# Attention over image tokens: the value projection moves behind the exponentials' product

## The chip, the cores and the metric

The kernel runs on one core of a Trainium2 chip. The metric is the device time of one execution in microseconds (us). TensorE (PE) multiplies matrices, VectorE (DVE), ScalarE (ACT) and GpSimd (POOL) work element by element, and SyncE (SP) issues most of the transfers. Each engine runs its own instructions in their written order, and semaphores tie the engines to one another.

## The reference, cut to what matters

```python
qkv = einsum('oc,bchw->bohw', w_in, x) + b_in          # x: 32 x 256 x 32 x 32
q, k, v = split(qkv, 3, axis=1)
scores = einsum('bchw,bcHW->bhwHW', q, k) / sqrt(256)  # per image 1024 x 1024
h = einsum('bhwHW,bcHW->bchw', softmax(scores), v)
out = einsum('oc,bchw->bohw', w_out, h) + b_out + x
```

There are 32 images (batches of one) of 1024 tokens with 256 channels each, in float32.

## The kernel before, in words

**Algebra.** The query and key weights are multiplied once into one matrix A, so that the scores of an image are x^T A x plus a bias for each key (`sk`); what depends on the query alone cancels in the softmax. In the same way w_out and the value weights are one matrix `wv` of 256 x 256. The kernel projects x to `g` = A x and to `v` = (w_out w_v) x in token-major form (tokens on partitions, 256 channels in the free dimension), with one more column of `wv` that gives `sk`. The product of `v` with the exponentials is then the output itself, once it is divided by the sum of the exponentials (`scale_output`) and the residual is added (`add_residual`).

**Precision.** Each operand of a large product is split into a rounded part `hi` (ACT) and the rest `lo` (POOL or DVE), and a product is three passes: lo hi, hi lo and hi hi. All tensors that PE reads exist as such pairs.

**Tiling.** Queries are taken in two halves of 512, keys in eight tiles of 128. A score tile is 128 keys x 512 queries: 2 channel blocks x 3 passes = 6 matmuls of 512 columns (`product`, L732). The values product of a half adds up eight key tiles into two PSUM banks (`pv`), 2 x 8 x 3 = 48 matmuls (L806). A batch has 4 `g` tiles of 6 matmuls with 512 columns and 8 `v` tiles of 6 matmuls with 258 columns (`project`, L746). PSUM has eight banks: a ring of four for scores and projections, two for `pv`, one for the running maximum `mx`, and one for the maximum spread over all partitions, `mb`, whose columns also serve for small gathers.

**Order on PE** for batch b: scores of half 0, values of half 1 of batch b-1, scores of half 1, values of half 0, projections of batch b+1 (`batch`, L869).

**The other engines, per half.** ACT copies score tiles out of the ring and adds `sk` (`take_scores`, L395). DVE keeps the running maximum (L493), reduces it and spreads it over the partitions (`maximum_everywhere`, L672), and subtracts it chunk by chunk, four chunks of two key tiles (L570). ACT takes the exponentials of a chunk in place (`exp_chunk`, E0 to E3) and rounds it (`round_p`, R0 to R3). POOL forms the rest (`split_p`, L289) and adds up the denominators (`sum_chunk`, `sum_pair`). DVE turns the sums into reciprocals in the layout of the output (`quad_sum` to `spread_rden`) and scales the two output blocks out of `pv`. POOL adds the residual, SP stores half an image. POOL also splits x of the next batch (`split_x`) and ACT rounds it (`round_x`) and keeps the residual with the biases (`keep_residual`). For the last part of a batch, the order on ACT of E, R and the projections' roundings is written out in `ACT_ORDER` (L72).

**What PE waits for.** Scores wait until a ring slot has been read (`scores_out`, `proj_out`), values for `e_lo` of their chunk and for the scaling of the half before, projections for `x_lo` and a ring slot.

Of the kernel before, what the change touches and what calls it, by code (L numbers as in the profile page):

```python
# [31 lines left out]
def attention_program(nc, x, w_in, b_in, w_out, b_out, out):  # L32
    B, C, H, W = x.shape
    P = 128
# [13 lines left out]
    VW = C + 2  # L48
    LINE = 512
    VROW = C + LINE // 4  # L50
# [4 lines left out]
    PROJ = GT + KT  # L55
    MAXES = KT - 1
    assert HALVES == 2 and B % 2 == 0 and SCORES % RING == 0 and PROJ % RING == 0


    PROJECTIONS = []  # L60
    for th in range(HALVES):
        PROJECTIONS += [("g", th, cb) for cb in range(CB)]
        PROJECTIONS += [("v", th, kt) for kt in range(KT // HALVES * th, KT // HALVES * (th + 1))]


    SCALES = 4
    DIVIDE = SCALES + CB

    ACT_ORDER = "E0 E1 R0 E2 R1 E3 P0 P1 P2 R2 P3 P4 P5 R3"  # L72
    DVE_ORDER = "M0 M1 M2 M3"

    ACT_ORDER_FIRST = "P0 E0 P1 P2 E1 P3 R0 P4 P5 P6 P7 E2 P8 R1 P9 E3 P10 P11 R2 R3"
    DVE_ORDER_FIRST = "M0 P0 M1 P1 P2 M2 P3 P4 P5 M3 P6 P7"

    assert CHUNKS == 4 and CB == 2 and PROJ >= 10

    PROJECTIONS_FIRST = [p for p in PROJECTIONS if p[0] == "g"] + [p for p in PROJECTIONS if p[0] == "v"]  # L80

    def order(text):
        steps = [(step[0], int(step[1:])) for step in text.split()]
        done = sum(kind == "P" for kind, _ in steps)
        return steps + [("P", t) for t in range(done, PROJ)]

    def proj_at(b, r):
        return (PROJ + SCORES) * b + r  # L90

    def score_at(b, j, kt):
        return (PROJ + SCORES) * b + PROJ + KT * j + kt

# [10 lines left out]
    b_out_v = b_out.rearrange("(t p) -> p t", p=P)  # L105

    with ExitStack() as ctx:
# [10 lines left out]
        win = sb("win", [P, 3 * CB, C])  # L118
        wout = sb("wout", [P, CB, C])
# [12 lines left out]
        wv = {p: sb(f"wv_{p}", [P, CB, VROW], F32R) for p in ("hi", "lo")}  # L132
# [13 lines left out]
        s = [sb(f"s{j}", [P, KT, QH]) for j in range(HALVES)]  # L146
        e = {p: sb(f"e_{p}", [P, KT, QH], F32R) for p in ("hi", "lo")}
# [27 lines left out]
        ones_ready = sem("ones_ready")  # L175
        x_loaded = [sem(f"x_loaded{th}") for th in range(HALVES)]
# [5 lines left out]
        wout_t_full = sem("wout_t_full")  # L182
        wout_t_ready = sem("wout_t_ready")
# [14 lines left out]
        ring_full = sem("ring_full")  # L198
        scores_out = sem("scores_out")
        proj_hi = sem("proj_hi")  # L200
        proj_out = sem("proj_out")
# [35 lines left out]
        def _(sp):  # L237
# [9 lines left out]

            def store(b, j):
                sp.wait_ge(o_ready, HALVES * b + j + 1)
                sp.dma_start(out_v[b, :, :, j * QH:(j + 1) * QH], o[j][:]).then_inc(out_stored[j], 16)  # L250
# [3 lines left out]
            load_half(0, 0)  # L254
            sp.dma_start(wout[:], w_out_v).then_inc(wout_loaded, 16)
            sp.dma_start(win[:, 2 * CB:, :].rearrange("p (n t) c -> p n t c", t=CB),
                         w_in_v[:, 2:]).then_inc(wv_loaded, 16)
            load_half(0, 1)
            sp.dma_start(bv_row[:], b_in[2 * C:3 * C].unsqueeze(0).broadcast_to([P, C])).then_inc(bv_loaded, 16)
            load(1)  # L260

            def batch(b):
                store(b - 1, 0)
                load(b + 1)
                store(b - 1, 1)
# [13 lines left out]
        def _(pool):  # L279
            def split_x(b, th):  # L280
                part = slice(th * QH, (th + 1) * QH)
                pool.wait_ge(x_hi, HALVES * b + th + 1)
                nc.gpsimd.tensor_tensor(xs["lo"][:, :, part], raw[:, :, part],  # L283
                                        xs["hi"][:, :, part].bitcast(F32), ALU.subtract).then_inc(x_lo, 1)

# [32 lines left out]
            for p in ("hi", "lo"):  # L318
                nc.gpsimd.memset(wv[p][:, :, C + 1:VW].bitcast(F32), 0.0).then_inc(consts_ready, 1)
# [3 lines left out]
            for th in range(HALVES):  # L323
                split_x(0, th)

            def batch(b, par, first=False, last=False):
                h = HALVES * b
                if not first:
                    add_residual(b - 1, 0, 1 - par)
                if first:  # L330
                    pool.wait_ge(e_lo, 1)
                for c in range(1 if first else 0, CHUNKS):
                    split_p(h, 0, c)
                if not first:
                    add_residual(b - 1, 1, 1 - par)
                    sum_chunk(h, 0, 1)
                if not last:
                    for th in range(HALVES):
                        split_x(b + 1, th)
                if first:  # L340
                    sum_chunk(h, 0, 1)
                for c in range(2, CHUNKS):
                    sum_chunk(h, 0, c)
                sum_pair(h)
# [23 lines left out]
        def _(act):  # L368
            def round_x(b, th):
# [3 lines left out]
                wait(act, ring_full, score_at(b - 1, th, KT - 1) + 1)  # L373
                nc.scalar.copy(xs["hi"][:, :, part], raw[:, :, part]).then_inc(x_hi, 1)  # L374

            def keep_residual(b, par):
# [3 lines left out]
                for cb in range(CB):  # L380
# [3 lines left out]
            def round_proj(b, par, t, tiles=PROJECTIONS):  # L384
                act.wait_ge(ring_full, proj_at(b, t) + 1)
                kind, th, i = tiles[t]
                if kind == "g":
                    nc.scalar.activation(g["hi"][:, i, th * QH:(th + 1) * QH], ring[t % RING][:], ACT.Identity,  # L388
                                         bias=gq[:, i:i + 1]).then_inc(proj_hi, 1)
                else:  # L390
                    nc.scalar.activation(sk[:, i:i + 1], ring[t % RING][:, C:C + 1], ACT.Identity,
                                         bias=cqk[:, 0:1]).then_inc(sk_ready, 1)
                    nc.scalar.copy(v[par]["hi"][:, i, :], ring[t % RING][:, 0:C]).then_inc(proj_hi, 1)

            def take_scores(b, j, kt):  # L395
                if kt == 0:
# [3 lines left out]
                    act.wait_ge(sk_ready, KT * (b + 1))  # L400
                act.wait_ge(ring_full, score_at(b, j, kt) + 1)
                nc.scalar.activation(s[j][:, kt, :], ring[kt % RING][:], ACT.Identity,  # L402
                                     bias=sk[:, kt:kt + 1]).then_inc(scores_out, 1)
# [28 lines left out]
            for t in range(PROJ):  # L432
                round_proj(0, 0, t, PROJECTIONS_FIRST)
            act.wait_ge(fb_ready, 1)
            keep_residual(0, 0)

            def batch(b, par, first=False, last=False):
                h = HALVES * b
                for kt in range(KT):
                    take_scores(b, 0, kt)  # L440

                early = RING if first else 0
                for kt in range(early):
                    take_scores(b, 1, kt)
# [6 lines left out]
                else:  # L451
                    exponentials(h, 0)
                for kt in range(early, KT):
                    take_scores(b, 1, kt)
                    if not first and kt < 2:
                        round_p(h, 0, CHUNKS - 2 + kt)
                if not last:
                    for th in range(HALVES):
                        round_x(b + 1, th)
                if last:  # L460
                    for c in range(CHUNKS):
# [448 lines left out]
```

## Time and profile before

| | |
|---|---|
| median of 3 runs | 1772.15 us (1772.14 to 1772.81) |
| profiled execution | 1771.84 us, span of its instructions 1770.0 us |
| PE busy | 1764.0 us |
| DVE busy | 1384.1 us |
| ACT busy | 1177.6 us |
| POOL busy | 1440.4 us |
| transfers | 68.51 MB, mean 39 GB/s |

The span runs from the first to the last instruction; the rest of the time lies outside it. Busy time says how long an engine had an instruction in work, not that this work sets the end; that is for the chain of waits and the timelines. PE's granted clock is shown for each of 40 slices of the span.

### The profile page before, as it was taken

Reading aid. Unit: us, or ns where it says so; the run is one execution under the profiler, and the core shown is the slowest. Engines: PE = TensorE matmul, PEld = TensorE weight load, DVE = VectorE, ACT = ScalarE, POOL = GpSimd, SP = SyncE. Lnnn points to the kernel's source line nnn. Section 1 sums busy time; section 2 is a strip of 40 time slices with the busy share of each in tenths; the row PEclk is TensorE's granted clock in tenths of the full one; section 3 lists DMA queues with packets and bytes.
Section 4 is the critical chain, followed back from the end, with each engine's and each line's share of the span. In section 5 each row is a group of like instructions: output and inputs, shape, how many; then the busy total and the mean of one; then the engine's idle time right before and its main releaser. Section 6 shows DMA issues by size and latency. Waiting matters only on the chain.

```text
span 1770.0 us, 27870 instructions
## 1 busy us (share of the span) xinstructions
PE 1764.0 (100%) x8508; PEld 1490.9 (84%) x8508; DVE 1384.1 (78%) x2570; ACT 1177.6 (67%) x1793; POOL 1440.4 (81%) x645
## 2 busy tenths in 40 slices
PE   9999999999999999999999999999999999999998
PEld 8888888888888888888888888888888888888887
DVE  6877877778877778777787777877778877788778
ACT  5767666666666766767667667666676666666664
POOL 1998777987779877789777897777977779877787
PEclk9999999999999999999999999999999999999999
DMA  2011111011110011110111101101011110111100
GB/s 75 11 39 48 47 41 42 15 45 47 47 36 26 34 47 47 36 41 19 47 47 36 47 12 47 47 36 47 12 47 47 46 37 19 40 47 47 36 24 36
DMA packets 36353, 68.51 MB, mean 39 GB/s; under 512 B 2800, under 2 KB 3184, under 8 KB 36336
## 3 DMA queue, kind: packets, MB, share of 16 engines
q1 hardware_dynamic: 35520, 68.03, 11.1%
q10 hardware_dynamic: 816, 0.27, 0.1%
q8 instruction: 9, 0.15, 0.0%
q14 instruction: 8, 0.07, 0.0%
HBM read 34.74 MB, written 33.55 MB: 39 GB/s over the span
## 4 chain that ended last, share of the span: by engine, by line
PE 98%; POOL 1%; DVE 1%; issue 0%; ACT 0%; POOLq 0%; DVEq 0%
PE ring L732 59%; PE pv L806 38%; POOL e_lo L289 1%; POOL dsum L301 0%; PE ring L768 0%; PE pv L825 0%; PE pv L815 0%; POOL e_lo L294 0%; POOL o L313 0%; DVE s L570 0%; PE ring L851 0%; PE mb L815 0%; POOL dsum L307 0%; ACT e_hi L416 0%; PE ring L856 0%
## 5 line engine op out<-in xcount | busy, mean ns | idle before, releaser
L289 POOL TENSOR_TENSOR e_lo<-s,e_hi 128x1024 fp32r<-128x1024 f32 x254 | 603.7, 2411 | 297.1 <-ACT e_hi L416 297.1
L402 ACT ACTIVATE s<-ring,sk 128x512 f32<-128x512 f32 x512 | 352.6, 691 | 258.4 <-PE ring L732 256.9
L409 ACT ACTIVATE s<-s 128x1024 f32<-128x1024 f32 x256 | 271.2, 1059 | 254.5 <-DVE s L570 250.3
L806 PE MATMUL pv<-e_hi,v_lo 128*128 128x512 f32 x1008 | 392.2, 389 | 0.0
L806 PE MATMUL pv<-e_hi,v_hi 128*128 128x512 f32 x1008 | 392.1, 389 | 0.0
L806 PE MATMUL pv<-e_lo,v_hi 128*128 128x512 f32 x1008 | 392.1, 389 | 0.0
L493 DVE TENSOR_TENSOR mx<-mx,s 128x512 f32<-128x512 f32 x384 | 268.1, 698 | 111.4 <-ACT s L402 105.8
L732 PE MATMUL ring<-x_hi,g_lo 128*128 128x512 f32 x1024 | 315.7, 389 | 0.0
L732 PE MATMUL ring<-x_lo,g_hi 128*128 128x512 f32 x1024 | 315.5, 389 | 0.0
L732 PE MATMUL ring<-x_hi,g_hi 128*128 128x512 f32 x1024 | 315.3, 389 | 0.0
L301 POOL TENSOR_TENSOR dsum<-dsum,s 128x1024 f32<-128x1024 f32 x126 | 304.0, 2412 | 13.8
L570 DVE TENSOR_TENSOR s<-s,mb 128x1024 f32<-128x1024 f32 x256 | 295.7, 1216 | 2.2
L416 ACT CAST e_hi<-s 128x1024 fp32r<-128x1024 f32 x256 | 268.9, 1051 | 0.3
L732 PEld LDWEIGHTS ring<-x_lo,g_hi 128*128 128x128 f32 x1024 | 192.2, 188 | 40.3
L732 PEld LDWEIGHTS ring<-x_hi,g_hi 128*128 128x128 f32 x1024 | 192.2, 188 | 40.2
L806 PEld LDWEIGHTS pv<-e_hi,v_lo 128*128 128x128 f32 x1008 | 189.2, 188 | 39.5 <-POOL e_lo L289 0.2
L806 PEld LDWEIGHTS pv<-e_hi,v_hi 128*128 128x128 f32 x1008 | 189.2, 188 | 39.4
L806 PEld LDWEIGHTS pv<-e_lo,v_hi 128*128 128x128 f32 x1008 | 189.2, 188 | 39.2
L732 PEld LDWEIGHTS ring<-x_hi,g_lo 128*128 128x128 f32 x1024 | 190.1, 188 | 37.7
L584 DVE SCALAR_TENSOR_TENSOR g_lo<-ring,gq,g_hi 128x512 fp32r<-128x512 f32 x128 | 95.9, 751 | 160.2 <-ACT g_hi L388 160.2
L283 POOL TENSOR_TENSOR x_lo<-raw,x_hi 128x1024 fp32r<-128x1024 f32 x64 | 153.3, 2416 | 7.4 <-ACT x_hi L374 7.2
L301 POOL TENSOR_TENSOR dsum<-s 128x1024 f32<-128x1024 f32 x63 | 151.8, 2409 | 0.0
(96 smaller groups left out, 2361.9 us busy)
## 6 DMA issues: line engine op xcount, KB each, us to landing
raw<-in_x SPq DMA_DIRECT2D x64, 512.0 KB, 4.6
out<-o SPq DMA_DIRECT2D x63, 512.0 KB, 2.8
win<-in_L_conv_w_in SPq DMA_DIRECT2D x1, 512.0 KB, 3.7
wout<-in_L_conv_w_out SPq DMA_DIRECT2D x1, 256.0 KB, 6.3
win<-in_L_conv_w_in SPq DMA_DIRECT2D x1, 256.0 KB, 6.5
out<-o SPq DMA_DIRECT2D x1, 256.0 KB, 2.3
out<-o ACTq DMA_DIRECT2D x1, 256.0 KB, 2.7
bv_row<-in_L_conv_b_in SPq DMA_DIRECT2D x1, 128.0 KB, 6.9
```

What stands on the lines that cost most here:

```text
L283: nc.gpsimd.tensor_tensor(xs["lo"][:, :, part], raw[:, :, part], xs["hi"][:, :, part].bitcast(F32), ALU.subtract).then_inc(x_lo, 1)
L289: nc.gpsimd.tensor_tensor(e["lo"][:, part, :], s[j][:, part, :], e["hi"][:, part, :].bitcast(F32), ALU.subtract).then_inc(e_lo, 1)
L301: nc.gpsimd.tensor_tensor(dsum2[:], a, s[j][:, CHUNK * c:CHUNK * (c + 1), :], ALU.add).then_inc(sum_step, 1)
L402: nc.scalar.activation(s[j][:, kt, :], ring[kt % RING][:], ACT.Identity, bias=sk[:, kt:kt + 1]).then_inc(scores_out, 1)
L409: nc.scalar.activation(s[j][:, part, :], s[j][:, part, :], ACT.Exp, scale=SCALE).then_inc(exp_done, 1)
L416: nc.scalar.copy(e["hi"][:, part, :], s[j][:, part, :]).then_inc(e_hi, 1)
L493: nc.vector.tensor_tensor(mx[:], mx[:], s[j][:, kt, :], ALU.max).then_inc(max_step, 1)
L570: nc.vector.tensor_tensor(part, part, mb[:].unsqueeze(1).broadcast_to([P, CHUNK, QH]), ALU.subtract).then_inc(sub_done, 1)
L584: nc.vector.scalar_tensor_tensor(out=g["lo"][:, i, part], in0=ring[t % RING][:], scalar=gq[:, i:i + 1], in1=g["hi"][:, i, part].bitcast(F3 ...
L732: last = nc.tensor.matmul(dst, stationary(a, cb), moving(m_, cb), start=(i == 0), stop=(i == len(steps) - 1))
L806: last = nc.tensor.matmul(pv[ob][:], v[par][a][:, kt, ob * P:(ob + 1) * P], e[m_][:, kt, :], start=(kt == 0 and i == 0), stop=(kt == KT - ...
```

## The change

`x` comes a second time, token-major (`x_tok`, 1 MB per image), and w_out also transposed. The exponentials now multiply x itself: `xt`, token-major, rounded by ACT (`round_tokens`) and split by POOL (`split_tokens`), stands where `v` stood. The result `u` in `pv` (256 channels x 512 queries) is rounded by ACT (`round_u`) and split by DVE (`split_u`), and PE multiplies it by `wv` (`outputs`): 2 tiles of 6 matmuls with 512 columns per half. The eight value projections of a batch are gone, and with them the column that gave `sk`. DVE now computes `sk` from the token-major x: eight times a multiplication of 128 x 256 by a row `u_row` with a running sum (`key_bias_step`), two behind each of the last four maxima of half 1.

On PE, the outputs of half 1 of batch b-1 stand behind the scores of half 1, those of half 0 behind the projections of the next batch. `g` tiles 0 and 1 use ring slots 2 and 3, tiles 2 and 3 slots 0 and 1 (`G_SLOT`), and the outputs of the halves slots 2, 3 and 0, 1 (`OUT_SLOT`). POOL gets a new order: residual of half 0, tokens, four splits of half 0, all sums, x of the next batch, residual of half 1, four splits and sums of half 1. DVE scales the outputs of half 1 behind the subtractions, works out the denominators of half 0 in its own batch, and then splits `u` and `g`. In the first batch the weights product for `wv` moves behind the fifth score tile, and DVE splits the first half of x. The tail gets `outputs_tail`.

```diff
-        wv = {p: sb(f"wv_{p}", [P, CB, VROW], F32R) for p in ("hi", "lo")}
+        wv = {p: sb(f"wv_{p}", [P, CB, C], F32R) for p in ("hi", "lo")}
+        u_row = sb("u_row", [P, C])
...
-        v = [{p: sb(f"v{i}_{p}", [P, KT, C], F32R) for p in ("hi", "lo")} for i in range(2)]
-        sk = sb("sk", [P, KT])
+        xt = [{p: sb(f"xt{i}_{p}", [P, KT, C], F32R) for p in ("hi", "lo")} for i in range(2)]
+        products = sb("products", [P, C])
+        sk_sum = sb("sk_sum", [P, KT])
+        sk = [sb(f"sk{i}", [P, KT]) for i in range(2)]
+        u = {p: sb(f"u_{p}", [P, CB, QH], F32R) for p in ("hi", "lo")}
...
             def batch(b):
                 store(b - 1, 0)
                 load(b + 1)
+                sp.wait_ge(xt_lo, HALVES * (b + 1))
+                load_tokens(b + 1)
                 store(b - 1, 1)
...
+            def split_tokens(b, par, home=tok):
+                pool.wait_ge(sk_step, KT * (b + 1))
+                for th in range(HALVES):
+                    part = slice(th * KT // HALVES, (th + 1) * KT // HALVES)
+                    pool.wait_ge(xt_hi, HALVES * b + th + 1)
+                    nc.gpsimd.tensor_tensor(xt[par]["lo"][:, part, :], home[:, part, :],
+                                            xt[par]["hi"][:, part, :].bitcast(F32), ALU.subtract).then_inc(xt_lo, 1)
...
+                if not first:
+                    round_p(h, 0, CHUNKS - 2)
                 for kt in range(early, KT):
-                    take_scores(b, 1, kt)
-                    if not first and kt < 2:
-                        round_p(h, 0, CHUNKS - 2 + kt)
+                    take_scores(b, 1, kt, par)
+                    if not first and kt < CB:
+                        round_u(h - 1, kt)
+                    if not first and kt == CB:
+                        round_p(h, 0, CHUNKS - 1)
                 if not last:
                     for th in range(HALVES):
                         round_x(b + 1, th)
+                    for th in range(HALVES):
+                        round_tokens(b + 1, 1 - par, th)
+                for c in range(CHUNKS):
+                    exp_chunk(h + 1, 1, c)
+                    if c > 0:
+                        round_p(h + 1, 1, c - 1)
...
+                for cb in range(CB):
+                    round_u(h, cb)
+                if not last:
+                    round_p(h + 1, 1, CHUNKS - 1)
+                    for t in range(GT):
+                        round_g(b + 1, t)
...
+            def key_bias_step(b, kt, home=tok):
+
+                dve.wait_ge(tok_loaded, 16 * (b + 1))
+                wait(dve, sk_step, KT * b + kt)
+                nc.vector.scalar_tensor_tensor(
+                    out=products[:], in0=home[:, kt, :], scalar=1.0, in1=u_row[:],
+                    op0=ALU.mult, op1=ALU.mult, accum_out=sk_sum[:, kt:kt + 1]).then_inc(sk_step, 1)
+
+            def key_bias(b, par):
+                dve.wait_ge(sk_step, KT * (b + 1))
+                nc.vector.tensor_scalar(out=sk[par][:], in0=sk_sum[:], scalar1=cqk[:, 0:1], scalar2=None,
+                                        op0=ALU.add).then_inc(sk_ready, 1)
...
                 if not first:
-                    divide(b - 1, 1, range(DIVIDE))
+                    denominators(h - 1)
                 for kt in range(1, KT):
                     max_step_of(b, 1, kt)
+                    if not first and kt <= CB:
+                        split_u(h - 1, kt - 1)
+                    if not last and kt >= KT // 2:
+                        for n in range(2):
+                            key_bias_step(b + 1, 2 * (kt - KT // 2) + n)
+                if not last:
+                    key_bias(b + 1, 1 - par)
                 maximum_everywhere(h + 1)
+                for c in range(CHUNKS):
+                    subtract_max(h + 1, 1, c)
+                if not first:
+                    for ob in range(CB):
+                        scale_output(b - 1, 1, ob)
...
+                    denominators(h)
+                    for cb in range(CB):
+                        split_u(h, cb)
+                    for t in range(GT):
+                        split_g(b + 1, t)
...
+            def outputs(b, j, last=False):
+
+                h = HALVES * b + j
+                for ob in range(CB):
+                    if j == 1:
+                        pe.wait_ge(scores_out, scores_of(b + 1, 1, RING + ob) + 1)
+                    elif last:
+                        pe.wait_ge(scores_out, scores_of(b, 1, RING + CB + ob) + 1)
+                    else:
+                        pe.wait_ge(g_out, GT * (b + 1) + ob + 1)
+                    if ob == 0:
+                        wait(pe, wv_ready, CB)
+                        pe.wait_ge(u_hi, CB * (h + 1))
+                        pe.wait_ge(u_lo, CB * (h + 1))
+                    product(ring[OUT_SLOT[j][ob]][:],
+                            lambda a, cb: wv[a][:, cb, ob * P:(ob + 1) * P],
+                            lambda m_, cb: u[m_][:, cb, :], CB).then_inc(out_full, 1)
...
                 if not first:
                     values(b - 1, 1, 1 - par)
                 for kt in range(KT):
                     scores(b, 1, kt)
+                if first:
+                    pe.wait_ge(wv_ready, CB)
+                else:
+                    outputs(b - 1, 1)
                 values(b, 0, par)
                 if not last:
-                    for t in range(PROJ):
-                        project(b + 1, 1 - par, t)
+                    for t in range(GT):
+                        project(b + 1, t)
+                    outputs(b, 0)
```

## Rows read from the trace of the kernel before

**Rows 1.** The page: busy time of PE, and PE's granted clock in 40 slices.

```profile
PE 1764.0 (100%) x8508; PEld 1490.9 (84%) x8508; DVE 1384.1 (78%) x2570; ACT 1177.6 (67%) x1793; POOL 1440.4 (81%) x645
...
PEclk9999999999999999999999999999999999999999
```

**Rows 2.** Chain of waits, a middle stretch: start us, length us, what, count.

```profile
822.24 22.12 PE ring L732 x120
844.36 10.88 PE pv L806 x48
...
877.00 13.05 PE ring L732 x80
```

**Rows 3.** Table by stage, one period from 833.29 to 888.05: the sum.

```profile
sum 54.76, PE 54.76 PEld 46.29 DVE 42.98 ACT 36.78 POOL 45.33; mean PE 10.95 PEld 9.26 DVE 8.60 ACT 7.36 POOL 9.07
```

**Rows 4.** Timeline of PE, mid-run and tail: start us, length us, engine, line.

```profile
833.29 0.63 PE L732 MATMUL ring<-x_hi,g_lo 128*128 128x512 f32 x2
...
1756.09 0.50 PE L768 MATMUL ring<-e_hi,v_lo 128*128 128x512 f32 x1
```

**Rows 5.** Timeline of ACT in that period.

```profile
856.95 0.66 ACT L402 ACTIVATE s<-ring,sk 128x512 f32<-128x512 f32 x1
857.52 1.03 ACT L416 CAST e_hi<-s 128x1024 fp32r<-128x1024 f32 x1
858.46 0.68 ACT L402 ACTIVATE s<-ring,sk 128x512 f32<-128x512 f32 x1
...
866.15 0.69 ACT L402 ACTIVATE s<-ring,sk 128x512 f32<-128x512 f32 x1 [0.67 <-PE ring L732]
...
872.82 2.19 ACT L409 ACTIVATE s<-s 128x1024 f32<-128x1024 f32 x2 [4.09 <-DVE s L570]
...
878.72 0.67 ACT L388 ACTIVATE g_hi<-ring,gq 128x512 fp32r<-128x512 f32 x1
```

**Rows 6.** Groups by line and form: busy us, mean ns; idle before.

```profile
L289 POOL TENSOR_TENSOR e_lo<-s,e_hi 128x1024 fp32r<-128x1024 f32 x254 | 603.7, 2411 | 297.1 <-ACT e_hi L416 297.1
...
L588 DVE TENSOR_TENSOR v_lo<-ring,v_hi 128x256 fp32r<-128x256 f32 x256 | 108.0, 422 | 52.9 <-ACT v_hi L393 52.8
```

**Rows 7.** Timeline of POOL in that period.

```profile
836.76 4.94 POOL L301 TENSOR_TENSOR dsum<-dsum,s 128x1024 f32<-128x1024 f32 x2
841.78 1.29 POOL L307 TENSOR_TENSOR dsum<-dsum 128x512 f32<-128x512 f32 x1
...
854.26 9.52 POOL L289 TENSOR_TENSOR e_lo<-s,e_hi 128x1024 fp32r<-128x1024 f32 x4 [8.84 <-ACT e_hi L416]
```

**Rows 8.** Page, transfers by issue: count, KB each, median us to landing.

```profile
raw<-in_x SPq DMA_DIRECT2D x64, 512.0 KB, 4.6
```

**Rows 9.** Timeline of DVE in that period.

```profile
834.56 0.71 DVE L524 STREAM_TRANSPOSE dsum_t<-dsum 128x512 f32<-128x512 f32 x1
...
838.58 1.23 DVE L489 TENSOR_REDUCE mx<-s 128x512 f32<-128x1024 f32 x1
839.72 0.68 DVE L597 TENSOR_TENSOR o<-pv,rb 128x512 f32<-128x512 f32 x1
840.31 0.69 DVE L493 TENSOR_TENSOR mx<-mx,s 128x512 f32<-128x512 f32 x1
...
866.97 0.70 DVE L493 TENSOR_TENSOR mx<-mx,s 128x512 f32<-128x512 f32 x1 [0.66 <-ACT s L402]
867.70 0.72 DVE L498 STREAM_TRANSPOSE mx_t<-mx 128x512 f32<-128x512 f32 x1
...
871.56 4.62 DVE L570 TENSOR_TENSOR s<-s,mb 128x1024 f32<-128x1024 f32 x4
...
879.42 0.75 DVE L584 SCALAR_TENSOR_TENSOR g_lo<-ring,gq,g_hi 128x512 fp32r<-128x512 f32 x1 [3.24 <-ACT g_hi L388]
```

**Rows 10.** Timeline of the first batch, DVE and POOL.

```profile
42.31 1.23 DVE L576 TENSOR_TENSOR e_lo<-s,e_hi 128x1024 fp32r<-128x1024 f32 x1
...
44.47 7.14 POOL L289 TENSOR_TENSOR e_lo<-s,e_hi 128x1024 fp32r<-128x1024 f32 x3 [30.83 <-ACT e_hi L416]
```

More of the change, by code:

```diff
@@ L54, in attention_program, with scores_of @@
     GT = HALVES * CB
-    PROJ = GT + KT
     MAXES = KT - 1
[L57 to L93, printed above, removed]
+    assert HALVES == 2 and B % 2 == 0 and CHUNKS == 4 and CB == 2 and RING == 4 and KT == 8
+    G_TILES = [(th, cb) for th in range(HALVES) for cb in range(CB)]
+    G_SLOT = (2, 3, 0, 1)
+    OUT_SLOT = ((2, 3), (0, 1))
+    def scores_of(b, j, kt):
+        return SCORES * b + KT * j + kt
     def wait(eng, sem, count):
@@ L333, in batch @@
                     split_p(h, 0, c)
+                if first:
+                    for th in range(HALVES):
+                        split_x(b + 1, th)
+                for c in range(1, CHUNKS):
+                    sum_chunk(h, 0, c)
+                sum_pair(h)
+                if not first and not last:
+                    for th in range(HALVES):
+                        split_x(b + 1, th)
                 if not first:
                     add_residual(b - 1, 1, 1 - par)
[L336 to L344, printed above, removed]
                 if last:
@@ L395, in take_scores, with round_tokens, round_g @@
-            def take_scores(b, j, kt):
+            def round_tokens(b, par, th, home=tok):
+                part = slice(th * KT // HALVES, (th + 1) * KT // HALVES)
+                act.wait_ge(tok_loaded, 16 * (b + 1))
+                wait(act, pv_done, CHUNKS * HALVES * (b - 1))
+                nc.scalar.copy(xt[par]["hi"][:, part, :], home[:, part, :]).then_inc(xt_hi, 1)
+            def round_g(b, t):
+                act.wait_ge(g_full, GT * b + t + 1)
+                th, i = G_TILES[t]
+                nc.scalar.activation(g["hi"][:, i, th * QH:(th + 1) * QH], ring[G_SLOT[t]][:], ACT.Identity,
+                                     bias=gq[:, i:i + 1]).then_inc(g_hi, 1)
@@ L709, in batch @@
                     spread_rden(h + 1)
+                    for cb in range(CB):
+                        split_u(h + 1, cb, ring)
                     for ob in range(CB):
@@ new lines, in outputs_tail, with step @@
+            def outputs_tail(h):
+                def step(ob, cb, a, m_, start=False, stop=False):
+                    return nc.tensor.matmul(pv[ob][:], wv[a][:, cb, ob * P:(ob + 1) * P], u[m_][:, cb, :],
+                                            start=start, stop=stop)
+                pe.wait_ge(u_lo, CB * h)
+                pe.wait_ge(u_hi, CB * h + 1)
+                for ob in range(CB):
+                    step(ob, 0, "lo", "hi", start=True)
+                    step(ob, 0, "hi", "hi")
+                pe.wait_ge(u_lo, CB * h + 1)
+                for ob in range(CB):
+                    step(ob, 0, "hi", "lo")
+                pe.wait_ge(u_hi, CB * h + 2)
+                for ob in range(CB):
+                    step(ob, 1, "lo", "hi")
+                    step(ob, 1, "hi", "hi")
+                    if ob == 0:
+                        pe.wait_ge(u_lo, CB * h + 2)
+                    step(ob, 1, "hi", "lo", stop=True).then_inc(out_full, 1)
@@ L871, in batch @@
                     scores(b, 0, kt)
+                    if first and kt == KT // 2:
+                        pe.wait_ge(wout_t_loaded, 16)
+                        pe.wait_ge(wv_loaded, 16)
+                        pe.wait_ge(u_row_ready, 1)
+                        for c in range(CB):
+                            full = weights(pv[c][:, 0:C], lambda t: wv_in(t, c), lambda t: wout_t[:, t, :])
+                        full.then_inc(wv_full, 1)
                 if not first:
```

325 lines of the change are left out of this document (161 added, 164 removed).

## The prediction

> **What bounds the kernel now.** I read the engine line of the page first: TensorE (PE) is busy for 1764.0 of 1770.0 us [rows 1]. Busy can mean full or waiting, so the chain of waits came next. It is PE behind PE: 120 matmuls in 22.12 us, 48 in 10.88 us, and the pattern returns after 877.00 - 822.24 = 54.76 us [rows 2]. 10.88 / 48 = 0.2267 us for a matmul of 512 columns; 72 projection matmuls are then 22.12 - 10.88 = 11.24 us, of which 24 have 512 columns (5.44) and 48 have 258 (5.80, or 0.121 each). A batch is 192 + 24 long ones and 48 short ones with nothing between them. The table by stage gives the reserve of the others in such a period: DVE 42.98, ACT 36.78, POOL 45.33 of 54.76 us [rows 3]. Last I read the timelines of one period, from which all times below are taken, with zero at its first score matmul, 833.29 [rows 4].
>
> **The change part by part, PE.** Out per batch: 48 short matmuls, 5.80 us. In: two output products of 12 long ones, 24 x 0.2267 = 5.44. A period of 240 long matmuls is 54.40 us, 0.36 less: scores 0 at 0, values 1 of the batch before at 10.88, scores 1 at 21.76, its outputs at 32.64, values 0 at 35.36, projection at 46.24, outputs 0 at 51.68. Thirty periods save 10.8. The head loses 8 value projections (5.8) ahead of the first score; I take 5 off, since the first key biases wait for the token load (bounds 0 and 5.8). The tail gains two output products (5.44) and a copy, a split and the last matmuls behind the last value matmul (two instructions of about 0.7 and some 1.2 of PE): +7.9 (bounds 5.4 and 9). With the profiled run's 1771.84 (span 1770.0 plus 1.84; the median of the runs, 1772.15, lies 0.3 above it) the floor is 1771.84 - 5 - 10.8 + 7.9 = 1764, if PE never waits.
>
> **ACT.** Out: eight value roundings and eight bias copies. In: two token roundings and four copies of 512 out of PSUM. In total as before, and a third of the engine is free. What counts is order: R2 (rounding of chunk 2) moves ahead of the second half's score copies and two PSUM copies come between them. With the pitches of the timeline [rows 5] (0.94 behind a rounding, 0.58 behind a copy of 512), R2 is at 23.66 (the old place of the first copy, 856.95), copies at 24.60 and 25.77; PE needs the first before 27.20, so it does not wait.
>
> **POOL.** Two token splits are added, 2 x 2.41 = 4.82 (like [rows 6], L289): 50.2 of 54.40. The splits of half 0 start at 20.97 (854.26) as before [rows 7]; the last now waits for its later rounding and ends at 31.04. Three sums (2.53 apart), the pair sum (1.29) and two x splits follow, to about 44.7, then a residual add that waits for DVE's scaling, the four splits of half 1, its sums, the next residual add and the token splits, to 19.1 of the next period. The next half needs POOL at 20.97: 1.9 us of reserve; the product that uses chunk 0 starts 12 us later still. Cost nothing; were the cover gone, the excess counts one to one.
>
> **SP and the transfers.** 1 MB of tokens per batch is issued behind a store, two x loads and the end of the token splits, at about 19.2. Two loads of 512 KB land 4.6 us after issue [rows 8]; I estimate 7 to 9, so by 28. The first reader is at 30.86. A store stands behind it in the queue, but its buffer is written a period later. Nothing.
>
> **DVE, where it is decided.** Out: eight value splits. In: four splits of 512, and eight key-bias steps of 128x256 with a running sum, between the last maxima of half 1. Behind the second score copy (25.77 + 0.82 to the maximum, as 866.15 to 866.97 [rows 5, 9]) come: maximum 1 at 26.59, split 27.73 (1.14 behind the reduce), maximum 2 28.33, split 28.93, maximum 3 29.53 (0.60 each), maximum 4 30.26 (0.73, dependent), first bias step 30.86. Let a step last D. Two steps and a maximum then take 0.545 + 2D, and the transpose behind the last step starts at X = 32.64 + 8D. Before, it started at 34.41 (867.70). From X on: 3.86 to the first subtraction, 4.53 for four, two scalings 1.20, the denominators 4.02 (834.56 to 838.58), two splits 1.20, the first g split 0.75: X + 15.56 [rows 9]. ACT's chain reaches that split's input at the same time: X + 5.12 first exponential, 5.90 to R2 [rows 5], then two copies, a rounding and the g rounding, X + 14.81 in all. Outputs 0 wait for this g split, as they take its ring slot. A wait costs PE some 0.16 to get going (0.50 instead of 0.39, and the semaphore) [rows 4], so PE is late by d = X + 15.72 - 51.68 = X - 35.96 in each of 31 batches. The break-even d is 7.8 / 31 = 0.25.
>
> What is D? The trace has no such step. Undisturbed, the nearest row is the value split of 128x256, 0.42 [rows 6], so X = 36.0 and d about 0. But a bias step takes both its inputs from SBUF, and no DVE instruction of a period does: maxima, subtractions, scalings and splits have one in PSUM. The one group shown that has both in SBUF (L576, 1.23 us) ran in the first batch, at 42.31 on the trace, where POOL was idle until 44.47 [rows 10]. POOL in turn takes 2.41 us for 1024 elements and 1.29 for 512, 2.2 ns an element, where DVE takes 1.0 (1.23, and 0.70 for 512 [rows 9]): as if POOL fetched its two inputs in turn over one path of DVE's rate. If that path is DVE's second one, a bias step and a POOL instruction exclude each other, and POOL has work almost without a gap from 20.97 to 44.7. So D lies between 0.42 and 0.42 plus a POOL instruction, 2.83. I take the upper end, for the rate that POOL's rows show. Taking turns, the steps run at 31.04, 33.87 (behind the first sum), 36.70, 39.53, 41.25 (pair sum), 44.09, 46.92 (x splits) and 47.38: X = 47.9, d = 11.95. The sum: 1764 + 31 x 11.95 = 2135 us.
>
> The Trainium skill, "SBUF — State Buffer", section "Who interferes with whom", says that a VectorE instruction with two SBUF inputs contends with a GpSimd instruction that reads SBUF, and that the one that starts first holds the shared ports until it ends. By that rule the upper end holds; without it the lower. No row here shows it.
>
> **The rivals.** (1) *No exclusion, short step.* D = 0.42 to 0.43: the step is an ordinary instruction, PE waits for at most 0.14, and the floor decides: 1764 to 1768, faster. For it: every DVE row beside POOL's is steady (L588 0.42, g split 0.75). Against: none of those needs a second SBUF input. It decides wherever d is under 0.14.
>
> (2) *No exclusion, but the running sum costs.* A step of 0.435 to 0.46 gives d of 0.16 to 0.36 and 1769 to 1775, no change; one of up to 0.50 gives 0.68 and 1785. For it: the g split, of the same operation, is 0.07 longer than a scaling of its size (0.75 and 0.68 [rows 9]). Against: that may be its pointer operand.
>
> (3) *The step runs at half rate.* 256 elements at 1.0 ns more make D = 0.69, d = 2.2, 1764 + 68 = 1832. The g split, with one input in PSUM, does not run so, which speaks against it. "Vector Engine (DVE) Microarchitecture Reference" of the Trainium skill, section "Points that are easy to get wrong", says that scalar_tensor_tensor with two sources in SBUF that are not bf16 runs at half rate; no row here has such an instruction.
>
> (4) *Exclusion, but a pair of steps passes together.* Then a pair (0.88) runs at 31.04, 34.33, 37.62 and 40.91, each behind a sum from the second on: X = 41.9, d = 5.9, 1947. For it: the second step of a pair follows within 0.04 us. Against: POOL's next instruction has then stood waiting longer.
>
> That the change does not lower PE's work is no rival: the count of matmuls is in the code.
>
> **How the numbers follow.** 0.2% (3.5 us) is about what this kernel's runs can tell from no change. Exclusion by turns 0.45; (4) 0.05; (3) 0.08; (2) 0.22, of which 0.10 within 0.2% and 0.12 above; (1) 0.20. Faster 0.20, same 0.10, slower 0.70. The likeliest's own range is 1947 to 2240: below, pairs; above, the restart of a PE that now stands still for 8 us (the third projection tile waits for the first scaling, X + 9.1 = 57.0 against 48.96). PE's granted clock shows 9 in all 40 slices of the page [rows 1], but no pause of that length lies in them; were it at its lower level behind the pause, twelve matmuls' time more a period would add 2.7 us, 84 in all, and with seven handovers of 0.1 the top is 2240. To hold 8 in 10 the range must take in (2) to (4) and part of (1): 1767 to 2240, leaving out 0.12 below and 0.05 above.
>
> **What would show it.** In the profile after: the eight bias steps stretch over 17 us of a period where 5 would do, each start at the end of a POOL instruction, or their mean is near 2 us; PE idles near 8 us before the third projection tile and near 4 before outputs 0; the period is 66.3. If their mean is under 0.5 and each starts behind its neighbour whatever POOL does, the exclusion is wrong, and the g split's end against 51.68 tells (1) from (2). A PE wait at the values, or for the token load, would mean that I mis-sized POOL or SP. A second batch that starts later than 5 us ahead of today's would break the head's term.

## The result, and the profile after

The changed kernel takes 2108.86 us (median of 4 runs, 2107.41 to 2109.21), the kernel before 1772.14 beside it: a ratio of 1.190, 95% interval 1.1877 to 1.1919. The forecast was 2135, in a range of 1767 to 2240.

The page of the changed kernel answers to [rows 1]: busy time of the engines, and the engines' shares of the chain that ended last.

```profile
PE 1852.3 (88%) x7732; PEld 1504.0 (71%) x7732; DVE 1761.2 (84%) x2987; ACT 1160.0 (55%) x1473; POOL 1607.0 (76%) x706
...
PE 55%; DVE 28%; issue 14%; ACT 2%; DVEq 1%; POOL 0%; ACTq 0%; POOLq 0%
```

PE no longer fills the span, and 28% of the chain is DVE. DVE is busy for 377 us more than before; its groups (total us and mean ns of one behind the first bar) say where.

```profile
L619 DVE SCALAR_TENSOR_TENSOR products<-tok,u_row 128x256 f32<-128x256 f32 x248 | 414.0, 1670 | 4.5
...
L619 DVE DVE_READ_ACCUMULATOR products<-tok,u_row 128x1 f32 x248 | 19.1, 77 | 0.0
...
L619 DVE SCALAR_TENSOR_TENSOR products<-s,u_row 128x256 f32<-128x256 f32 x8 | 3.4, 424 | 0.7
```

L619 is the key-bias step. The eight of the head, where POOL waits, take 424 ns each, as a value split of this size did [rows 6]. The 248 of the batches take 1670 ns on average; 248 x 1.246 = 309 us of the 377 are this excess. Timeline of DVE in one period, whose score 0 starts at 999.63 (answers to [rows 9]):

```profile
1029.67 0.70 DVE L521 TENSOR_TENSOR mx<-mx,s 128x512 f32<-128x512 f32 x1
1030.28 0.43 DVE L619 SCALAR_TENSOR_TENSOR products<-tok,u_row 128x256 f32<-128x256 f32 x1
...
1030.74 2.50 DVE L619 SCALAR_TENSOR_TENSOR products<-tok,u_row 128x256 f32<-128x256 f32 x1
...
1033.78 2.02 DVE L619 SCALAR_TENSOR_TENSOR products<-tok,u_row 128x256 f32<-128x256 f32 x1
...
1035.85 2.50 DVE L619 SCALAR_TENSOR_TENSOR products<-tok,u_row 128x256 f32<-128x256 f32 x1
...
1038.88 0.90 DVE L619 SCALAR_TENSOR_TENSOR products<-tok,u_row 128x256 f32<-128x256 f32 x1
...
1039.83 2.51 DVE L619 SCALAR_TENSOR_TENSOR products<-tok,u_row 128x256 f32<-128x256 f32 x1
...
1042.88 2.03 DVE L619 SCALAR_TENSOR_TENSOR products<-tok,u_row 128x256 f32<-128x256 f32 x1
...
1044.95 0.42 DVE L619 SCALAR_TENSOR_TENSOR products<-tok,u_row 128x256 f32<-128x256 f32 x1
...
1045.55 0.71 DVE L526 STREAM_TRANSPOSE mx_t<-mx 128x512 f32<-128x512 f32 x1
```

And of POOL in the same stretch ([rows 7]):

```profile
1028.02 2.40 POOL L296 TENSOR_TENSOR e_lo<-s,e_hi 128x1024 fp32r<-128x1024 f32 x1 [0.29 <-ACT e_hi L428]
1030.38 2.58 POOL L308 TENSOR_TENSOR dsum<-s 128x1024 f32<-128x1024 f32 x1
1033.10 4.96 POOL L308 TENSOR_TENSOR dsum<-dsum,s 128x1024 f32<-128x1024 f32 x2
1038.14 1.36 POOL L314 TENSOR_TENSOR dsum<-dsum 128x512 f32<-128x512 f32 x1
1039.46 5.16 POOL L282 TENSOR_TENSOR x_lo<-raw,x_hi 128x1024 fp32r<-128x1024 f32 x2
1055.30 2.38 POOL L320 TENSOR_TENSOR o<-o,res 128x1024 f32<-128x1024 f32 x1 [10.68 <-DVE o L638]
```

Lay one over the other. The step of 1030.74 ends at 1033.24, 0.28 behind POOL's first sum (1032.96). Those of 1033.78, 1035.85, 1038.88, 1039.83 and 1042.88 end the same way behind each following POOL instruction. The last meets no POOL work and takes 0.42. So one step passes between two POOL instructions (0.28 or 0.29 us behind the recorded end of the one that it waited for), and the transpose starts 45.92 us into the period, not 34.41. What waits for it, in the list of waits (us in total, times, longest):

```profile
ACT s L421 <- DVE s L598: 555.5, 64, 17.3
...
PE ring L787 <- DVE o L638: 178.7, 30, 6.0
```

The second wait is that of the third projection tile. Timeline of PE there, a pair of matmuls in a row, and below it the granted clock of these stretches (the number behind the busy times):

```profile
1048.14 0.61 PE L787 MATMUL ring<-x_hi,at_hi 128*128 128x512 f32 x2
1054.68 1.22 PE L787 MATMUL ring<-x_hi,at_lo 128*128 128x512 f32 x2 [5.92 <-DVE o L638]
1055.69 1.06 PE L787 MATMUL ring<-x_lo,at_hi 128*128 128x512 f32 x2
...
1061.29 0.70 PE L787 MATMUL ring<-u_hi,wv_lo 128*128 128x512 f32 x2 [1.12 <-DVE g_lo L611]
1061.83 0.63 PE L787 MATMUL ring<-u_lo,wv_hi 128*128 128x512 f32 x2
```

```profile
1055.20:1058.00 2.80, 2.80 (x8) 2.17 (x7) 2.54 (x10) 2.80 (x5) 2.70 (x2) 0.50 0.00 0
...
1061.30:1064.10 2.80, 2.80 (x12) 2.32 (x13) 2.35 (x4) 0.51 (x1) 2.80 (x2) 1.00 0.00 0
```

After the pause of 5.92 us PE runs at 0.50, the lower level (1.2 GHz), and a pair takes 1.06 us where it took 0.61. Outputs 0 (1061.29) wait for g_lo all the same, so here the slow tiles cost nothing. In three of four periods score 0 follows score 0 by 64.49 us, in each fourth by 65.97: there outputs 0 run at the lower level too, as in the period with this row, behind a wait of 2.15. What makes it each fourth is open. The mean of 30 periods is 64.90.

```profile
606.91 1.19 PE L787 MATMUL ring<-u_hi,wv_lo 128*128 128x512 f32 x2 [2.15 <-DVE g_lo L611]
```

### The profile page after: what moved, and what is told of

It reads as the page before. It is cut to its first block, busy times and chain, and to the rows that moved or that the text cites. A ratio compares the mean times of both kernels' runs of the same rounds, so it can differ in the third digit from the quotient of the medians.

```text
span 2107.4 us, 27162 instructions
## 1 busy us (share of the span) xinstructions
PE 1852.3 (88%) x7732; PEld 1504.0 (71%) x7732; DVE 1761.2 (84%) x2987; ACT 1160.0 (55%) x1473; POOL 1607.0 (76%) x706
## 4 chain that ended last, share of the span: by engine, by line
PE 55%; DVE 28%; issue 14%; ACT 2%; DVEq 1%; POOL 0%; ACTq 0%; POOLq 0%
PE ring L787 38%; PE pv L901 16%; DVE products L619 8%; DVE s L598 5%; DVE o L638 2%; DVE u_lo L630 1%; DVE den L583 1%; DVE g_lo L611 1%; DVE mb L546 1%; DVE m L540 1%; DVE mx_t L526 1%; DVE mb L528 1%; ACT s L414 1%; DVE mb L554 1%; DVE dsum_t L552 1%
## 5 line engine op out<-in xcount | busy, mean ns | idle before, releaser
L619 DVE SCALAR_TENSOR_TENSOR products<-tok,u_row 128x256 f32<-128x256 f32 x248 | 414.0, 1670 | 4.5
L320 POOL TENSOR_TENSOR o<-o,res 128x1024 f32<-128x1024 f32 x63 | 151.0, 2397 | 326.8 <-DVE o L638 326.8
L901 PE MATMUL pv<-e_hi,xt_lo 128*128 128x512 f32 x1008 | 392.5, 389 | 0.0
L901 PE MATMUL pv<-e_lo,xt_hi 128*128 128x512 f32 x1008 | 392.4, 389 | 0.0
L901 PE MATMUL pv<-e_hi,xt_hi 128*128 128x512 f32 x1008 | 392.4, 389 | 0.0
L787 PE MATMUL ring<-x_hi,at_lo 128*128 128x512 f32 x252 | 106.3, 511 | 179.1 <-DVE o L638 178.7
L901 PEld LDWEIGHTS pv<-e_hi,xt_lo 128*128 128x128 f32 x1008 | 189.3, 188 | 39.5 <-POOL e_lo L296 0.2
L901 PEld LDWEIGHTS pv<-e_lo,xt_hi 128*128 128x128 f32 x1008 | 189.3, 188 | 39.2
L901 PEld LDWEIGHTS pv<-e_hi,xt_hi 128*128 128x128 f32 x1008 | 189.3, 188 | 39.1
```

Source lines behind the costliest of these rows:

```text
L320: nc.gpsimd.tensor_tensor(o[j][:], o[j][:], res[par][:, :, j * QH:(j + 1) * QH], ALU.add).then_inc(o_ready, 1)
L619: nc.vector.scalar_tensor_tensor(out=products[:], in0=home[:, kt, :], scalar=1.0, in1=u_row[:], op0=ALU.mult, op1=ALU.mult, accum_out=sk_s ...
L787: last = nc.tensor.matmul(dst, stationary(a, cb), moving(m_, cb), start=(i == 0), stop=(i == len(steps) - 1))
L901: last = nc.tensor.matmul(pv[ob][:], xt[par][a][:, kt, ob * P:(ob + 1) * P], e[m_][:, kt, :], start=(kt == 0 and i == 0), stop=(kt == KT - ...
```

## The experiments

**Theory A**: a DVE instruction with both inputs in SBUF and a POOL instruction exclude each other; each waits until the other has ended. **B**: the step is slow by itself. **C**: both run at the same time at a shared rate. **D**: the loss is in the rest of the change. The edits are given in short form, not line by line.

**The step's second input out of SBUF.** mb's bank has 256 free columns once the maxima are subtracted; the row goes there each batch.

```
-  in1=u_row[:]                                  # SBUF
+  nc.vector.tensor_copy(mb[:, 256:512], u_row)  # behind the denominators of half 1 of the batch before
+  in1=mb[:, 256:512]                            # PSUM
-  VectorE: sk = sk_sum + cqk
+  ScalarE: sk = sk_sum + cqk
```

> The changed kernel with one operand of its eight steps moved: u_row is copied into the upper half of mb's PSUM bank once a batch, so that a step reads one operand from SBUF and one from PSUM; the addition of the constant to the eight sums goes to ScalarE. Nothing is left out. Theory A (a VectorE instruction with two SBUF operands and a GpSimd instruction exclude each other for the whole length of the other): the eight steps then run at 0.42 to 0.43 us mean instead of 1.67, the maximum of half 1 is ready some 9.5 to 10 us earlier, the wait of ScalarE's subtracted scores and of the third projection tile for VectorE goes, a period is about 54.4 us instead of 64.98, and the time is 1765 to 1785, near 1779, because the late start of batch 0 stays. Rival B (the step with its running sum is slow by itself, whatever POOL does): mean 1.67 and 2109 stay. Rival D (the cost lies in the rest of the change, such as the projection of the output or the longer head): the steps become shorter, but the period stays above 60 and the time above 1960.

1779.45 us, ratio 1.0042 (1.0028 to 1.0056). The group of the steps, and the sum of one period of 54.40 us (as [rows 3]):

```profile
L635 DVE SCALAR_TENSOR_TENSOR products<-tok,mb 128x256 f32<-128x256 f32 x248 | 103.1, 416 | 4.7
```

```profile
sum 54.40, PE 54.40 PEld 45.05 DVE 44.70 ACT 36.51 POOL 50.21; mean PE 54.40 PEld 45.05 DVE 44.70 ACT 36.51 POOL 50.21
```

Same operation, same running sum, same neighbours on POOL: 416 ns instead of 1670. PE is full, the transpose starts at 35.66, and the period is the 54.40 of the prediction's count. B falls, and D keeps at most the 7 us, net, by which this run lies above the kernel before.

**The steps alone, in the kernel before.** Eight unused steps a batch, once with both inputs in SBUF, once with the second in PSUM.

```
 max_step_of(b, 1, kt)
+if not last and kt >= 4:
+    two steps: probe = win[:, ...] * bv_row      # second run: * mb[:, 256:512]
```

> The kernel before with eight added VectorE steps per batch, two behind each of the last four maxima of half 1, of the form of the changed kernel (128x256, multiply with running sum, both operands in SBUF). Their result is used by nothing; all else, the token-major part, the bias and the output path, stays as before. Theory A: the steps are caught behind POOL's instructions as in the changed kernel, mean 1.5 to 1.8, the period grows by 8.5 to 10.5 us from 54.76, and the time is 2030 to 2100: the step alone makes the loss. Rival D (the rest of the change makes it): 1772 to 1800.

> As the run with eight added steps in the kernel before, but the second operand is read from mb's PSUM bank instead of SBUF. Theory A: nothing excludes them, mean 0.42 to 0.43; the eight add about 3.4 us to VectorE between the maxima and the transpose, most of it in slack of that stretch: 1772 to 1800. Rival B (slow by itself): as the run with both in SBUF, 2030 or more.

In SBUF 2295.96 us, ratio 1.296 (1.2934 to 1.2978); in PSUM 1780.03, ratio 1.0046 (1.0029 to 1.0063). The two groups:

```profile
L500 DVE SCALAR_TENSOR_TENSOR probe<-win,bv_row 128x256 f32<-128x256 f32 x248 | 556.5, 2244 | 4.3
```

```profile
L500 DVE SCALAR_TENSOR_TENSOR probe<-win,mb 128x256 f32<-128x256 f32 x248 | 103.2, 416 | 4.3
```

So the step with two SBUF inputs makes such a loss, and a larger one, with nothing else of the change. But the time is 200 us more than Theory A allowed. DVE and POOL in one period of the SBUF run:

```profile
1045.17 12.52 DVE L500 SCALAR_TENSOR_TENSOR probe<-win,bv_row 128x256 f32<-128x256 f32 x1
```

```profile
1045.49 2.42 POOL L316 TENSOR_TENSOR o<-o,res 128x1024 f32<-128x1024 f32 x1
1047.85 2.48 POOL L304 TENSOR_TENSOR dsum<-s 128x1024 f32<-128x1024 f32 x1
1050.25 4.82 POOL L286 TENSOR_TENSOR x_lo<-raw,x_hi 128x1024 fp32r<-128x1024 f32 x2
1054.99 4.96 POOL L304 TENSOR_TENSOR dsum<-dsum,s 128x1024 f32<-128x1024 f32 x2
```

The first step of each batch but the first stands behind five POOL instructions in a row. It passes at 1057.3, where the second of the last two sums has to wait 0.14 us for the first. So a turn is not granted at every seam.

**POOL's instructions halved.** The changed kernel, with each sum and each x split beside the steps cut into two of 128x512.

```
-  tensor_tensor(dsum2, a, s[two tiles])         # 128x1024
+  for n in 0, 1: tensor_tensor(dsum2[:, n], a[:, n], ...)   # 128x512; x_lo likewise
```

> The changed kernel with GpSimd's instructions beside the steps cut in two: each sum of two chunks (128x1024, 2.4 to 2.5 us) and each split of the input (128x1024, 2.58 us) becomes two instructions of 128x512. The work and the VectorE program are the same. Theory A (exclusion for a whole GpSimd instruction, by turns): each wait is half as long, the blocked steps last 1.2 to 1.35 us instead of 2.0 to 2.5, all eight lie in the stretch so the mean is 1.0 to 1.2, the transpose behind the last step comes 4 to 5 us earlier than at 45.9, the period is 60 to 61 and the time 1940 to 1990. Rival C (the two share the port's rate as long as both run, so a step is slowed in proportion to the overlap): mean 1.67 and 2109 stay, within 15 us. Rival B (slow by itself): the same, unchanged.

2042.06 us, ratio 1.152 (1.1504 to 1.1542). From the DVE timeline, and the group of the addition of cqk (L628; mean 299 ns in the changed kernel):

```profile
1058.81 1.39 DVE L622 SCALAR_TENSOR_TENSOR products<-tok,u_row 128x256 f32<-128x256 f32 x1
...
1060.73 0.91 DVE L622 SCALAR_TENSOR_TENSOR products<-tok,u_row 128x256 f32<-128x256 f32 x1
```

```profile
L628 DVE TENSOR_SCALAR sk<-sk_sum,cqk 128x8 f32<-128x8 f32 x32 | 37.6, 1176 | 1.1
```

The wait follows the length of POOL's instruction: 1.39 instead of 2.50, mean 1095 ns. The same POOL work in other pieces changes the wait, so C falls. The transpose came 3.3 to 3.7 us earlier, at 42.2 to 42.7, not 4 to 5, as the addition of cqk is now caught too. The time fell by 67 us, not 120 to 170; much of the rest is on PE:

```profile
1022.01 1.19 PE L790 MATMUL ring<-u_hi,wv_lo 128*128 128x512 f32 x2 [3.58 <-DVE g_lo L614]
1022.99 1.06 PE L790 MATMUL ring<-u_lo,wv_hi 128*128 128x512 f32 x2
```

The waits have moved: 2.22 us ahead of the third projection tile, 3.58 ahead of outputs 0. Now outputs 0 run at the lower clock, here six pairs in 5.25 us instead of 2.72 (4.2 to 5.3 over the periods, mean 4.7, against 3.3 in the changed kernel), and nothing hides that. A shorter stall cost more clock.

**Where does a waiting step pass?** Three runs of one execution each: the steps one maximum earlier in the changed kernel, and the added steps of the kernel before one maximum earlier and later.

```
-if not last and kt >= 4:          # pairs behind maxima 4 to 7
+if not last and 3 <= kt < 7:      # first and second run
+if not last and kt >= 5:          # third: behind 5, 6 and, four, 7
```

> The changed kernel with the eight steps one maximum earlier: pairs behind the maxima of tiles 3 to 6 of half 1 instead of 4 to 7. The first step is then asked for some 1.5 us ahead of the end of GpSimd's last e_lo split, in a row of four splits that follow each other without a gap, and the next GpSimd instruction (the first sum, which waits for nothing) follows without a gap too. Theory A1 (by turns: the waiting VectorE instruction passes at the end of the GpSimd instruction in which it asked): the first step ends about 0.3 us after that split, having taken 1.7 to 2.0 us. Theory A2 (in a row of GpSimd instructions without a gap the waiting step passes only where GpSimd itself pauses, as in the run that adds steps to the kernel before, where the first step took 12.5 us through five GpSimd instructions): the first step passes only behind the first sum, whose successor waits for it, and takes 4.2 to 4.6 us. The time by A1 is 2105 to 2135, by A2 2115 to 2160.

> The run that adds steps to the kernel before (both operands in SBUF), with the pairs one maximum earlier, behind the maxima of tiles 3 to 6. The first step is then asked for 1.5 to 2 us ahead of the end of GpSimd's last e_lo split instead of 0.4 to 0.8. Theory A3 (a step asked for shortly ahead of the end of a GpSimd instruction, when the next has been handed out already, passes at none of the seams that follow without a pause): here it was asked for early enough, passes at the end of that split, takes 1.7 to 2.3 us, the sum of the eight is 14 to 17 us and the time 2080 to 2200. Theory A4 (it is this row of GpSimd instructions, add, sum, two splits, sum, that lets nothing pass, whenever it is asked for): the first step takes 13 to 14 us, passes behind the first dependent sum, and the time stays within 2285 to 2340.

> The same with the pairs one maximum later (behind the maxima of tiles 5, 6 and twice 7). The first step is then asked for about 1 us after GpSimd's addition of the residual has started. Theory A3: it passes at the end of that addition, takes 1.2 to 1.8 us, and the time is 2080 to 2200. Theory A4: the first step takes 10.5 to 11.5 us and passes behind the first dependent sum; the time is 2260 to 2310.

The first: 2115.99 us. DVE, and POOL beside it:

```profile
1032.93 1.16 DVE L619 SCALAR_TENSOR_TENSOR products<-tok,u_row 128x256 f32<-128x256 f32 x1
```

```profile
1031.40 2.41 POOL L296 TENSOR_TENSOR e_lo<-s,e_hi 128x1024 fp32r<-128x1024 f32 x1 [0.30 <-ACT e_hi L428]
1033.76 2.58 POOL L308 TENSOR_TENSOR dsum<-s 128x1024 f32<-128x1024 f32 x1
```

The step ends at 1034.09, 0.28 behind the split (1033.81), though the sum followed without a pause: A1, by turns. It was asked for 0.88 us ahead of the split's end, later than I had thought, hence 1.16 and not the 1.7 to 2.0 expected. The time lies in the ranges of both theories and decides nothing; the row does. The other two: 2298.54 and 2293.37 us, first step 13.64 and 11.17 us, both passing at the same place as in the run above: A4, and A3 falls. Whenever it asks in that row of POOL instructions, the step waits to POOL's own pause. The first batch of the three runs with added steps has another row (three e_lo splits, two x splits, the sums); there the steps go by turns, and the first takes 2.36, 2.18 and 1.52 us.

What makes that row different is open. The rows show only this: wherever a step passed at a seam without a pause, POOL had come out of a pause, or had just been made to wait, at most two instructions before the one in which the step asked; in the row that let nothing pass it asked in the fourth or fifth instruction behind a pause. That was not tested by itself.

**What is left without the exclusion.** With the row in PSUM, three stalls of PE remained: 3.32 us ahead of score 0, 10.44 ahead of outputs 0 of batch 0, 1.44 in the tail.

```
 head, DVE:     g split 2 and 3 between the steps, not behind them
 batch 0:       u and g of batch 1 ahead of the exponentials of half 1;
                steps for batch 1 behind the subtractions
 last batch:    POOL adds the residual of the batch before behind its splits
```

> The run with u_row in PSUM, with its stalls at both ends moved out of the way; nothing is left out. At the start, VectorE splits the third and fourth g tile between the eight steps instead of behind them. In batch 0, ScalarE and VectorE make u and the next batch's g ahead of the exponentials of half 1, and the eight steps for batch 1 come behind the subtraction of the maxima. In the last batch GpSimd adds the residual of the batch before behind the splits that the output waits for. Theory A (with the exclusion gone, the rest of the change saves 0.36 us of TensorE work in each period and only three stalls are left: 3.32 us ahead of the first scores, 10.44 us ahead of the first output product of batch 0, 1.44 us in the tail, and the low clock behind the first two): 1779.5 less 13 to 17, that is 1762 to 1767, faster than the kernel before by 5 to 10 us. Rival D (the rest of the change has a cost of its own in batch 0 and in the tail that no order hides): 1774 to 1780, no gain over the kernel before.

1770.71 us, ratio 0.9993 (0.9984 to 1.0002): no change, and 4 us above what was expected. Score 0 starts at 15.38 and the old stalls are gone, but a new one stands in batch 1:

```profile
69.59 1.22 PE L815 MATMUL ring<-x_hi,g_lo 128*128 128x512 f32 x2 [8.09 <-DVE o L657]
```

The steps now stood ahead of the denominators of half 0, which the scaling of outputs 0 needs, and PE needs their slots. The next version splits the steps: three among the maxima, one ahead of the denominators, four behind the scaling.

> The run before this one of the same idea (row in PSUM, reordered) left one new stall: TensorE waited 8.09 us in batch 1 for the scaled outputs, since the eight steps stood ahead of the denominators of half 0 on VectorE, and the low clock behind that wait made two scores take 2.2 us each. Here three of these steps go into VectorE's wait among the maxima of half 1 of batch 0, one ahead of the denominators, and four behind the scaling of the outputs. Theory A (that stall alone held it at 1770.7): TensorE waits 4 to 5 us there instead of 8.1, and the time is 1766 to 1769, faster than the kernel before by 3 to 6 us. Rival D (batch 0 has a cost that no order hides): 1770 or more.

```profile
66.69 1.22 PE L821 MATMUL ring<-x_hi,g_lo 128*128 128x512 f32 x2 [4.25 <-DVE o L658]
```

1767.67 us, ratio 0.9973 (0.9964 to 0.9982): a gain of 0.27% on the kernel before, small, but the interval leaves out 1. The period of 54.40 us, 0.36 less than before, is in it 29 times.

## Why the prediction was right, and where it was not

The forecast's sum beside the trace (score 0 of the kernel before starts at 22.45 in batch 0, 66.60 in batch 1, 1709.45 in batch 31):

| term | predicted | measured | off by |
|---|---|---|---|
| score 0 of batch 0 | 22.45 - 5 = 17.45 | 21.24 | +3.8 |
| batch 0 | 44.15 + 11.95 = 56.10 | 69.15 | +13.0 |
| 30 periods | 30 x 66.35 = 1990.5 | 30 x 64.90 = 1946.9 | -43.6 |
| last batch to the end of the span | 60.55 + 7.9 = 68.45 | 70.08 | +1.6 |
| outside the span | 1.84 | 1.8 | 0 |
| sum | 2134.3 | 2109.2 | -25 |

*What bounds it, and the exclusion.* Right: PE's bound passed to DVE because eight steps stretch over 15 us, and the runs in PSUM and the added steps show that it is the second SBUF input beside POOL. What the prediction concluded from POOL's 2.2 ns an element and from the one such DVE group of the first batch [rows 6, 10] came true; whether POOL is slower because it fetches two inputs over one path, as it argued, no run shows. The Trainium skill, "SBUF — State Buffer", section "Who interferes with whom", states this exclusion; the trace agrees, 1670 ns beside POOL and 424 without.

*By turns.* Right for this kernel; rival 4 (pairs) falls, as only one step passes at a time. The size of a turn was wrong: 2.83 us was POOL's instruction plus a whole step. Taking a blocked step's start as its end less 0.42, the steps run at 30.65, 33.19, 35.75, 38.30, 39.74, 42.29, 44.86 and 45.32: a turn of 2.55 (1.44 at the pair sum), since a step begins 0.14 before POOL's recorded end and lies over the pause that two dependent sums have anyway. That makes 1.67 us over the row of steps, and the first started 0.39 earlier; the transpose stood at 45.92 instead of 47.9.

*Half rate and running sum (rivals 3, 2).* Both fall: 424 and 416 ns with the sum, and its read (77 ns) lies in the last part of the step itself (1030.63 to 1030.71, where the step ends). "Vector Engine (DVE) Microarchitecture Reference" of the Trainium skill, section "Points that are easy to get wrong", has scalar_tensor_tensor with two SBUF sources that are not bf16 at half rate; the measurement differs and decides: the 424 ns of the head, with both in SBUF, are the 422 of a split with one. Nor does the wait hang on the running sum: the plain multiplication `wb` of the head, with both inputs in SBUF, took 0.68 us in the kernel before, where POOL was idle, and 1.61 in the changed kernel, where POOL splits tokens until 22.83.

```profile
16.77 0.68 DVE L644 TENSOR_TENSOR wb<-wout,bv_row 128x512 f32<-128x512 f32 x1
```

```profile
21.77 1.61 DVE L683 TENSOR_TENSOR wb<-tok,bv_row 128x512 f32<-128x512 f32 x1
```

*Signs foretold.* PE idles 5.9 us ahead of the third projection tile (8 said), as the transpose came 2 us earlier than said, and 1.1 ahead of outputs 0 (4 said), as PE restarts at the lower level: the two tiles last 5.5 us (1054.68 to 1060.17) and eat most of the second wait. The prediction left the clock out of its sum and gave it up to 2.7 us a period in its range. Against 54.40 + 45.92 - 35.96 = 64.36, the measured periods are 0.1 longer, each fourth 1.6, 0.5 on average.

*The head.* Mis-sized by 3.8 us. Removed were 5.8 us of projections, but score 0 takes the ring slot of g tile 2 and waits until it is split, and the eight steps and the addition of cqk stand ahead of that split on DVE. That addition met POOL's token split:

```profile
18.13 2.41 DVE L625 TENSOR_SCALAR sk<-sk_sum,cqk 128x8 f32<-128x8 f32 x1
```

```profile
18.17 4.66 POOL L290 TENSOR_TENSOR xt_lo<-s,xt_hi 128x1024 fp32r<-128x1024 f32 x2 [5.72 <-DVE products L619]
```

One SBUF tensor of eight elements a partition and one SBUF scalar, and it took as long as a POOL instruction. The first run with the reordered head starts score 0 at 15.4.

*Batch 0.* The step that failed most: it was priced as any other batch. It has no values and no outputs of a batch before, 13.6 us of PE work (10.88 + 2.72) that covers the same chain elsewhere, so PE stood still there:

```profile
85.11 1.22 PE L787 MATMUL ring<-u_hi,wv_lo 128*128 128x512 f32 x2 [21.18 <-DVE g_lo L611]
```

This error is also in the floor: without exclusion the time is 1779, not the 1764 to 1768 of rival 1. That is 7 us above the kernel before, twice the 3.5 us that the prediction counted as no change, where rival 1 said faster. It did not show in the total because the turns were oversized by more: that the sum came within 26 us of the measured time is in part luck.

*Periods, ACT, POOL, SP.* The 54.40 us of a period without waits was exact, as the run with the row in PSUM shows, and no wait for the token load or at the values appears. *Tail:* 1.6 more than said, 1.43 of it a wait for POOL's splits, which stand behind a residual add.

## What to carry to other kernels

Before giving VectorE an instruction with two SBUF inputs, look at what GpSimd does in that stretch: where it is busy without a pause, price each such instruction at one GpSimd instruction at least, and bring one input into PSUM (a 0.40 us copy a batch here). Price the first and last batch on their own: what covers a chain in the middle is missing there. A freed stall often uncovers the next in the order of one engine's queue, so place the moved work by what waits behind it.

## What the runs showed of the hardware that was not expected

A waiting step does not always get the next turn: it waited 11.2 to 13.6 us, to the end of the same row of five GpSimd instructions, against 2.5 in the changed kernel. A step asked for 0.14 us before GpSimd's recorded end ran undisturbed (0.43 us), and the GpSimd instruction behind it, where it followed without a pause, lasted 2.58 instead of 2.41. TensorE came back at 1.2 GHz behind the pauses of 3.58, 4.25, 5.92 and 8.09 us shown above, and what this cost depended on whether another wait followed that could take up the slow tiles: 0.1 us in most periods of the changed kernel, 1.5 to 2.5 us for the outputs in the run with halved GpSimd instructions.
